# Reordering TensorE's work in the last three sample groups of a recommendation model kernel

## The chip, the cores and the metric

The kernel runs on one core of a Trainium2 chip. The metric is device time in microseconds (us), the median of several executions; lower is better. The engines are named as the profile names them: PE is TensorE's matmuls, PEld its weight loads, DVE is VectorE, ACT is ScalarE, POOL is GpSimd, SP is SyncE.

## The reference

512 samples go through a small recommendation model in float32. A bottom network of three layers turns 13 dense numbers into `x` of width 128, 26 embedding rows of width 128 are fetched for each sample, all pairs of the 27 vectors are multiplied, and a top network (479 to 1024 to 1024 to 1) ends in a sigmoid.

```python
x = relu(dense_x @ bot_w0.T + bot_b0)
x = relu(x @ bot_w1.T + bot_b1)
x = relu(x @ bot_w2.T + bot_b2)
ly = vmap(lambda W, idx: W[idx])(emb_W, lS_i)          # 26 rows for each sample
T = concatenate([x[:, None, :], transpose(ly, (1, 0, 2))], axis=1)
Z = einsum('bid,bjd->bij', T, T)
R = concatenate([x, Z[:, _LI, _LJ]], axis=1)           # 128 + 351 columns
z = relu(R @ top_w0.T + top_b0)                        # "layer 0", 479 -> 1024
z = relu(z @ top_w1.T + top_b1)                        # "layer 1", 1024 -> 1024
p = sigmoid(z @ top_w2.T + top_b2)
```

## The kernel before, in words

The samples are cut into 16 groups of 32 (`BLOCKS`), numbered m = 0 to 15. For each group the kernel does, in this order:

- POOL fetches embedding rows with indirect DMAs (L220), one call for 128 rows, 104 calls in all, in the order of the groups. An odd group has six calls, an even group seven (the seventh brings the last two tables for this group and the next). The first four (or five) calls of a group are its first half, the last two its second half.
- PE transposes the fetched rows (L399, full 128x128 tiles): `embeddings(m, 0)` and `embeddings(m, 1)`, one run of transposes for each half. ACT copies the first half to `vecs` (L235), DVE the second (L345). The very last call of the last group has a transpose of its own, `embeddings_last` (L404), and a DVE copy of its own (L350).
- PE forms the pair products (L426) in two halves, the first into the PSUM bank `zb`, the second into `spare`. ACT and DVE copy them to `zs` (L257, L357).
- PE moves the products into another order through `rr` (L496), and DVE transposes them into `r` (L363).
- Layer 0: `x_part(m)` (L436) multiplies the x part into the bank `l0`, and the main part (L508, 24 matmul records) adds `r` times its weights. ACT applies the ReLU into `h0` (L263), DVE transposes it into `h0_t` (L370).
- Layer 1 (L417) is eight steps (`layer1(m, first, end)`); each step is eight matmul records. DVE then takes the dot product with the last weights (L318, L320).

PE executes in the order in which its program is written, so this order is what decides which wait is covered by other work. The program of group m spreads the layer 1 steps of group m-1 over the places at which PE would wait for ACT or DVE. Six numbers, `held_of(m)`, say up to which step each place goes: before the second run of transposes `embeddings(m, 1)` come the steps up to held[0] (issued at L516, at the end of the program of group m-1, behind its layer 0 and `embeddings(m, 0)`), then up to held[1] ahead of the first half of the products, up to held[2] between the two halves, up to held[3] ahead of the `rr` matmuls, up to held[4] between `x_part` and layer 0, and up to held[5] behind layer 0. `HELD` holds for most groups, `HELD_LAST` for the last ones. In the last group there is one place more: the steps up to `MIDDLE` stand ahead of `embeddings_last`.

`x_part(m)` waits for ACT to have read the bank `l0` of group m-1 (`h0_act`). In the kernel before, `x_part(15)` stands at the end of group 14, ahead of `embeddings(15, 0)`.

The last group has no group behind it to fill its waits; its layer 1 runs at the end by itself (L529), in two halves, followed by the last dot products, a final matmul (L536), the sigmoid and the output DMA.

Of the kernel before, what the change touches and what calls it, by code (L numbers as in the profile page):

```python
# [7 lines left out]
ACT = mybir.ActivationFunctionType  # L8
# [31 lines left out]
DENSE, BOT0, BOT1 = 13, 512, 256  # L40
C0, C1 = BOT0 // P, BOT1 // P
W1_DMAS = 4
HELD = (0, 3, 4, 6, 6, 8)
HELD_LAST = ((2, 4, 5, 6, 6, 8), (3, 5, 5, 6, 7, 8))
MIDDLE = 4


def program(nc, idx, bot_first, bot_biases, bot_rest, top_w0x_t, top_w0z_t, top_w1_t, top_rest, emb, out):
    with ExitStack() as ctx:
# [102 lines left out]
        def shared_pairs(m):  # L152
            return [m // 2] if m % 2 == 0 else []

        def held_of(m):
            return HELD_LAST[m - BLOCKS] if m >= BLOCKS - len(HELD_LAST) else HELD

# [66 lines left out]
        @block.scalar  # L224
        def _(act):
            def relu_bias(dst, src, bias):
                nc.scalar.activation(dst, src, ACT.Relu, bias=bias).then_inc(bot_act, 1)

            def embeddings(m):
                act.wait_ge(em_mm, 2 * m + 1)  # L230
                if m == 0:
                    act.wait_ge(cleared, 1)
                if m >= BUFS:
                    act.wait_ge(z_mm, m - BUFS + 1)
                nc.scalar.activation(em_dst(m, 0), em_src(0), ACT.Copy).then_inc(em_act, 1)  # L235

            for i in range(C0 // 2, C0):
                act.dma_start(bot_a[i * Q:i * Q + DENSE, :], bot_first[i]).then_inc(bot0_in, 16)
            act.dma_start(bot_b[:, :], bot_biases).then_inc(bot1_in, 16)
            act.dma_start(bot_c[:, :], bot_rest).then_inc(bot2_in, 16)  # L240
            act.wait_ge(warm_set, 1)
            nc.scalar.activation(first_act[:, :], warm[:, 0:1], ACT.Sigmoid)
            act.wait_ge(bot1_in, 16)
            act.wait_ge(bot_mm, 1)
            relu_bias(bx0[:, 0, :], zb[:, :], bb0[:, 0:1])
            act.wait_ge(bot_mm, 3)
            relu_bias(bx0[:, 2, :], spare[:, :], bb0[:, 2:3])
            act.wait_ge(bot_mm, C0 + 1)
            relu_bias(bx1[:, 0, :], l1[0][:, :], bb1[:, 0:1])
            embeddings(0)  # L250
            act.wait_ge(bot_mm, C0 + C1 + 1)
            relu_bias(x_t[:, :], zb[:, :], bb2[:, 0:1])
            for m in range(BLOCKS):
                act.wait_ge(zh_mm, m + 1)
                if m > 0:
                    act.wait_ge(ra_mm, m)
                nc.scalar.activation(zs[:, 1:NF, 0:ZH].rearrange("p f g -> p g f"),  # L257
                                     zb[:, 0:ZH * TABLES].rearrange("p (g f) -> p g f", f=TABLES), ACT.Copy).then_inc(z_act, 1)
                act.wait_ge(l0_mm, m + 1)
                if m > 0:  # L260
                    act.wait_ge(h0_dve, m)
                if m < BLOCKS - 1:
                    nc.scalar.activation(h0[:, :], l0[:, 0:NJ], ACT.Relu).then_inc(h0_act, 1)  # L263
                else:
                    nc.scalar.activation(h0[:, 0:NH], l0[:, 0:NH], ACT.Relu).then_inc(h0_act, 1)
                    nc.scalar.activation(h0[:, NH:NJ], l0[:, NH:NJ], ACT.Relu).then_inc(h0_act, 1)
                if m < BLOCKS - 1:
                    embeddings(m + 1)
            nc.scalar.activation(first_act[:, :], warm[:, 0:1], ACT.Sigmoid)
            act.wait_ge(rest_in, 16)  # L270
            act.wait_ge(lt_mm, 1)
            nc.scalar.activation(probs[:, :], zb[0:BLOCKS, 0:Q], ACT.Sigmoid, bias=b2_col[0:BLOCKS, 0:1])\  # L272
                .then_inc(probs_done, 1)
# [110 lines left out]
        def _(pe):  # L384
# [45 lines left out]
            def x_part(m):  # L430
                if m == 0:
                    pe.wait_ge(w0x_in, 16)
                else:
                    pe.wait_ge(h0_act, m)
                for j in range(S):
                    nc.tensor.matmul(l0[j * Q:(j + 1) * Q, 0:NJ], x_t[:, m * Q:(m + 1) * Q],  # L436
                                     w0x[:, j * NJ:(j + 1) * NJ], start=True, stop=False)

            def warm_up(count):
# [26 lines left out]
            for m in range(BLOCKS):  # L466
                held = held_of(m)
                embeddings(m, 1)
                if m == BLOCKS - 1:
                    layer1(m - 1, held[0], MIDDLE)  # L470
                    embeddings_last()
                layer1(m - 1, MIDDLE if m == BLOCKS - 1 else held[0], held[1])
                pe.wait_ge(em_act, m + 1)
                pe.wait_ge(em_dve, m + 1)
                if m % 2 == 0:
                    pe.wait_ge(pair_dve, m // 2 + 1)
                if m == 0:
                    pe.wait_ge(cleared, 1)
                else:
                    pe.wait_ge(z_act, m)  # L480
                products(m, zb, 0, ZH).then_inc(zh_mm, 1)
                layer1(m - 1, held[1], held[2])
                if m > 0:
                    pe.wait_ge(zh_dve, m)
                products(m, spare, ZH, GB).then_inc(z_mm, 1)
                layer1(m - 1, held[2], held[3])

                pe.wait_ge(z_act, m + 1)
                pe.wait_ge(zh_dve, m + 1)
                if m == 0:  # L490
                    pe.wait_ge(rr_set, 1)
                else:
                    pe.wait_ge(r_dve, m)
                for a, at, k, first, end in PLACES:
                    out_a = rr[a * Q:a * Q + M, 0:P].rearrange("p (s w) -> p s w", s=S)
                    last = nc.tensor.matmul(out_a[:, :, at:at + end - first], zs[:, FC * k:FC * (k + 1), :],  # L496
                                            ident_s[:, :, first:end], start=True, stop=True)
                last.then_inc(ra_mm, 1)
                if m < BLOCKS - 1:
                    x_part(m)  # L500
                layer1(m - 1, held[3], held[4])

                if m == 0:
                    pe.wait_ge(w0z_in, 16)
                pe.wait_ge(r_dve, m + 1)
                for c in range(FC):
                    for j in range(S):
                        last = nc.tensor.matmul(l0[j * Q:(j + 1) * Q, 0:NJ], r[:, c, :, :],  # L508
                                                w0z[:, c, j * NJ:(j + 1) * NJ], start=False, stop=(c == FC - 1))
                last.then_inc(l0_mm, 1)  # L510
                layer1(m - 1, held[4], held[5])
                if m < BLOCKS - 1:
                    if m == BLOCKS - 2:
                        x_part(m + 1)
                    embeddings(m + 1, 0)
                    layer1(m, 0, held_of(m + 1)[0])  # L516

# [73 lines left out]
```

## Time and profile before

| | |
|---|---|
| median of 3 runs | 151.5 us (151.33 to 151.67) |
| the profiled execution | 151.59 us, of which the span in the trace is 149.7 us |
| PE busy | 138.0 us, 92% of the span |
| PEld busy | 80.4 us, 54% |
| POOL busy | 100.7 us, 67% |
| DVE busy | 45.6 us, 30% |
| ACT busy | 26.7 us, 18% |

A busy share tells how long records of an engine cover the span, not whether that engine sets the end; the chain of work, the waits and the order of time are needed for that. Matmul records overlap, so what a piece of PE's program costs is read as the distance between the start of its first matmul and the start of what follows.

### The profile page before, as it was taken

To read this page: it belongs to the slowest core of one execution; us is meant where nothing else is said; L and a number is where in the kernel's file an instruction comes from. 1 tells how busy PE (TensorE), PEld (TensorE's weight loads), DVE (VectorE), ACT (ScalarE), POOL (GpSimd) and SP (SyncE) were. 2 spreads that over 40 slices of the span, in tenths; PEclk is the share of its full clock that TensorE was granted. 3 is DMA by queue.
4 is the path that set the end of the run, shared out by engine and by line. 5 is a ranking of instruction groups with operands and counts; after the bars stand their busy time and mean duration, and the time that the engine had idled before them with its cause. 6 is when DMAs were issued, how large, how long until landed. Compare 5 with 4: busy or idle time off the path is not lost.

```text
span 149.7 us, 6785 instructions
## 1 busy us (share of the span) xinstructions
PE 138.0 (92%) x3100; PEld 80.4 (54%) x3100; DVE 45.6 (30%) x152; ACT 26.7 (18%) x57; POOL 100.7 (67%) x118
## 2 busy tenths in 40 slices
PE   6979978999999999999999999798989899999993
PEld 1234445656565656565656465454546465654582
DVE  3700142233323333333333232414142322323240
ACT  2400131212121212121212121102021211211010
POOL 6777777777777777777777777777777777750000
PEclk9999999999999999999999999999999999999999
DMA  3999996222222222122222212222222222220000
GB/s 88 413 367 402 398 400 213 59 56 54 57 56 58 55 57 55 55 56 58 56 54 56 58 55 56 58 53 57 55 55 56 58 58 54 57 54 3 4 4 1
DMA packets 4932, 14.65 MB, mean 98 GB/s; under 512 B 2164, under 2 KB 2164, under 8 KB 4264
## 3 DMA queue, kind: packets, MB, share of 16 engines
q0 software_dynamic: 3328, 6.82, 17.5%
q1 hardware_dynamic: 1236, 6.68, 11.6%
q10 hardware_dynamic: 340, 0.73, 1.3%
q8 instruction: 24, 0.39, 1.1%
q14 instruction: 4, 0.03, 0.1%
HBM read 14.22 MB, written 0.00 MB: 95 GB/s over the span
## 4 chain that ended last, share of the span: by engine, by line
POOL 57%; issue 19%; PE 18%; DMA 4%; DVE 1%; ACT 0%; DVEq 0%; ACTq 0%
POOL rows L220 57%; PE l L417 8%; PE l L508 3%; DMA rows<-in_emb,idx_all 2%; PE em L399 1%; DMA idx_raw<-in_idx 1%; PE l L529 1%; PE em L529 1%; PE l L436 1%; PE rr L496 1%; PE spare L426 1%; PE zb L426 1%; DVE junk L380 0%; DVE idx_cut L281 0%; ACT probs L272 0%
## 5 line engine op out<-in xcount | busy, mean ns | idle before, releaser
L220 POOL DMA_INDIRECT rows<-in_emb,idx_all x104 | 98.3, 945 | 31.9 <-issue 31.4
L417 PE MATMUL l<-w,h_t 128*32 128x256 f32 x960 | 65.7, 382 | 0.2 <-DVE h_t L370 0.2
L417 PEld LDWEIGHTS l<-w,h_t 128*32 128x32 f32 x960 | 28.1, 109 | 14.9 <-issue 2.5
L508 PE MATMUL l<-w0z,r 128*32 128x256 f32 x384 | 24.0, 383 | 2.3 <-DVE r L363 2.0
L508 PEld LDWEIGHTS l<-w0z,r 128*32 128x32 f32 x384 | 11.0, 109 | 15.3 <-DVE r L363 9.4
L399 PE MATMUL em<-ident,rows 128*128 128x128 f32 x95 | 16.1, 286 | 2.9 <-DMA rows<-in_emb,idx_all 2.9
L399 PEld LDWEIGHTS em<-ident,rows 128*128 128x128 f32 x95 | 10.2, 141 | 12.4 <-issue 8.1
L370 DVE STREAM_TRANSPOSE h_t<-h 128x256 f32<-128x256 f32 x15 | 6.7, 446 | 30.7 <-ACT h L263 30.7
L357 DVE COPY zs<-spare 128x104 f32<-128x104 f32 x16 | 5.6, 348 | 32.4 <-PE spare L426 32.4
L263 ACT ACTIVATE h<-l 128x256 f32<-128x256 f32 x15 | 5.7, 383 | 51.3 <-PE l L508 51.3
L235 ACT ACTIVATE vecs<-em 128x512 f32<-128x512 f32 x16 | 10.1, 633 | 20.1 <-PE rr L399 12.2
L257 ACT ACTIVATE zs<-zb 128x104 f32<-128x104 f32 x16 | 5.9, 366 | 30.2 <-PE zb L426 30.2
L455 PE MATMUL l<-bx,bot_c 128*128 128x512 f32 x16 | 9.8, 782 | 0.8 <-DMA bot_c<-in_bot_rest 0.8
L436 PE MATMUL l<-w0x,x_t 128*32 128x256 f32 x128 | 10.5, 385 | 0.0
L426 PEld LDWEIGHTS zb<-vecs 128*32 128x32 f32 x512 | 7.7, 111 | 4.0 <-issue 1.6
L426 PEld LDWEIGHTS spare<-vecs 128*32 128x32 f32 x512 | 8.6, 111 | 1.4
L496 PEld LDWEIGHTS rr<-ident,zs 128*24 128x24 f32 x320 | 6.2, 102 | 5.2 <-issue 3.9
L363 DVE STREAM_TRANSPOSE r<-rr 128x128 f32<-128x128 f32 x16 | 5.1, 317 | 12.4 <-PE rr L496 12.4
L426 PE MATMUL zb<-vecs 128*32 128x26 f32 x512 | 7.5, 192 | 1.0 <-DVE vecs L333 1.0
L455 PEld LDWEIGHTS l<-bx,bot_c 128*128 128x128 f32 x16 | 4.0, 255 | 7.4 <-issue 5.0
L426 PE MATMUL spare<-vecs 128*32 128x26 f32 x512 | 7.9, 192 | 0.0
L496 PE MATMUL rr<-ident,zs 128*24 128x80 f32 (+6 forms) x320 | 7.3, 210 | 0.6 <-DVE zs L357 0.5
(75 smaller groups left out, 74.3 us busy)
## 6 DMA issues: line engine op xcount, KB each, us to landing
w<-in_top_w_t SPq DMA_DIRECT2D x4, 1024.0 KB, 16.0
rows<-in_emb,idx_all POOLq DMA_INDIRECT x104, 3.4
w0z<-in_top_w0z_t SPq DMA_DIRECT2D x1, 1536.0 KB, 9.5
bot_c<-in_bot_rest ACTq DMA_DIRECT2D x1, 640.0 KB, 6.2
w0x<-in_top_w0x_t SPq DMA_DIRECT2D x1, 512.0 KB, 3.7
rest<-in_top_rest SPq DMA_DIRECT2D x1, 256.5 KB, 19.8
bot_a<-in_bot_first ACTq DMA_DIRECT2D x2, 32.5 KB
bot_a<-in_bot_first SPq DMA_DIRECT2D x2, 32.5 KB
```

Of the source, the lines that this page charges most:

```text
L220: nc.gpsimd.indirect_dma_start(rows[:, c, :], None, emb, bass.IndirectOffsetOnAxis(idx_all[:, c:c + 1], 0))\
L235: nc.scalar.activation(em_dst(m, 0), em_src(0), ACT.Copy).then_inc(em_act, 1)
L257: nc.scalar.activation(zs[:, 1:NF, 0:ZH].rearrange("p f g -> p g f"), zb[:, 0:ZH * TABLES].rearrange("p (g f) -> p g f", f=TABLES), ACT.Co ...
L263: nc.scalar.activation(h0[:, :], l0[:, 0:NJ], ACT.Relu).then_inc(h0_act, 1)
L370: nc.vector.transpose(h0_to, h0[:, :]).then_inc(h0_dve, 1)
L399: last = nc.tensor.transpose(to, rows[:, c, :], ident[:, :])
L417: last = nc.tensor.matmul(l1[m % 2][n * Q:(n + 1) * Q, 0:NJ], h0_t[m % 2][:, at, :], w1[:, at, n * NJ:(n + 1) * NJ], start=(at == 0), stop ...
L426: last = nc.tensor.matmul(to[s * Q:(s + 1) * Q, g * TABLES:(g + 1) * TABLES], v, v[:, 1:NF], start=True, stop=True)
L436: nc.tensor.matmul(l0[j * Q:(j + 1) * Q, 0:NJ], x_t[:, m * Q:(m + 1) * Q], w0x[:, j * NJ:(j + 1) * NJ], start=True, stop=False)
L455: last = nc.tensor.matmul(b[:, :], bw1[:, c, i * P:(i + 1) * P], bx0[:, c, :], start=(c == 0), stop=(c == C0 - 1))
L496: last = nc.tensor.matmul(out_a[:, :, at:at + end - first], zs[:, FC * k:FC * (k + 1), :], ident_s[:, :, first:end], start=True, stop=True)
L508: last = nc.tensor.matmul(l0[j * Q:(j + 1) * Q, 0:NJ], r[:, c, :, :], w0z[:, c, j * NJ:(j + 1) * NJ], start=False, stop=(c == FC - 1))
```

## The change

It changes the order of PE's work, and one PSUM bank.

- `HELD`: held[4] goes from 6 to 7. In groups 1 to 12 one layer 1 step moves from behind layer 0 to between `x_part` and layer 0.
- `HELD_LAST` now covers three groups. Group 13 goes from (0, 3, 4, 6, 6, 8) to (2, 4, 4, 6, 6, 8): two steps stand between its two runs of transposes. Group 14 goes from (2, 4, 5, 6, 6, 8) to (4, 5, 5, 7, 7, 8). Group 15 goes from (3, 5, 5, 6, 7, 8) to (1, 4, 4, 6, 7, 8), and `MIDDLE` from 4 to 3.
- `x_part(15)` moves from the end of group 14 to the end of group 13. So that both groups' x parts can be held at once, layer 0 of group 14 uses columns 256 to 511 of the bank `zb` in place of `l0`.
- Ahead of the first half of the products of group 15, which write `zb`, PE also waits for ACT to have read layer 0 of group 14.

```diff
-HELD = (0, 3, 4, 6, 6, 8)
-HELD_LAST = ((2, 4, 5, 6, 6, 8), (3, 5, 5, 6, 7, 8))
-MIDDLE = 4
+HELD = (0, 3, 4, 6, 7, 8)
+HELD_LAST = ((2, 4, 4, 6, 6, 8), (4, 5, 5, 7, 7, 8), (1, 4, 4, 6, 7, 8))
+MIDDLE = 3
...
+        def l0_of(m):
+            return zb[:, NJ:2 * NJ] if m == BLOCKS - 2 else l0[:, 0:NJ]
...
-                    nc.scalar.activation(h0[:, :], l0[:, 0:NJ], ACT.Relu).then_inc(h0_act, 1)
+                    nc.scalar.activation(h0[:, :], l0_of(m), ACT.Relu).then_inc(h0_act, 1)
...
-                    pe.wait_ge(h0_act, m)
+                    pe.wait_ge(h0_act, min(m, BLOCKS - 2))
                 for j in range(S):
-                    nc.tensor.matmul(l0[j * Q:(j + 1) * Q, 0:NJ], x_t[:, m * Q:(m + 1) * Q],
+                    nc.tensor.matmul(l0_of(m)[j * Q:(j + 1) * Q, :], x_t[:, m * Q:(m + 1) * Q],
                                      w0x[:, j * NJ:(j + 1) * NJ], start=True, stop=False)
...
                     pe.wait_ge(z_act, m)
+                if m == BLOCKS - 1:
+                    pe.wait_ge(h0_act, m)
                 products(m, zb, 0, ZH).then_inc(zh_mm, 1)
...
-                        last = nc.tensor.matmul(l0[j * Q:(j + 1) * Q, 0:NJ], r[:, c, :, :],
+                        last = nc.tensor.matmul(l0_of(m)[j * Q:(j + 1) * Q, :], r[:, c, :, :],
...
                 if m < BLOCKS - 1:
-                    if m == BLOCKS - 2:
-                        x_part(m + 1)
+                    if m == BLOCKS - 3:
+                        x_part(BLOCKS - 1)
                     embeddings(m + 1, 0)
                     layer1(m, 0, held_of(m + 1)[0])
```

## Rows read from the trace of the kernel before

**Rows 1.** Page, parts 1 and 2: PE, and the granted clock in 40 slices.
```profile
PE 138.0 (92%) x3100; PEld 80.4 (54%) x3100; DVE 45.6 (30%) x152; ACT 26.7 (18%) x57; POOL 100.7 (67%) x118
...
PEclk9999999999999999999999999999999999999999
```

**Rows 2.** Waits of PE from 119 us to the end: total, times, longest.
```profile
PE em L399 <- DMA rows<-in_emb,idx_all: 0.7, 1, 0.7
```

**Rows 3.** Last row fetch (timeline), a chain piece, landing time of 51 fetches.
```profile
132.67 0.94 POOL L220 DMA_INDIRECT rows<-in_emb,idx_all  x1 [0.30 <-issue]
...
116.41 3.40 DMA rows<-in_emb,idx_all
...
DMA to landing us min/median/max: 2.5/2.8/3.4
```

**Rows 4.** Timeline, group 12 into 13: start, us, engine, line, work, records [idle before].
```profile
114.06 0.44 PE L426 MATMUL spare<-vecs 128*32 128x26 f32 x30
...
115.21 0.42 PE L496 MATMUL rr<-ident,zs 128*24 128x104 f32 x18
...
116.21 1.50 PE L508 MATMUL l<-w0z,r 128*32 128x256 f32 x24
...
118.20 0.45 DVE L370 STREAM_TRANSPOSE h_t<-h 128x256 f32<-128x256 f32 x1 [2.04 <-ACT h L263]
...
118.51 0.66 PE L399 MATMUL em<-ident,rows 128*128 128x128 f32 x4
...
119.86 0.44 PE L399 MATMUL em<-ident,rows 128*128 128x128 f32 x2 [0.69 <-DMA rows<-in_emb,idx_all]
...
120.22 1.50 PE L417 MATMUL l<-w,h_t 128*32 128x256 f32 x24
```

**Rows 5.** Timeline, group 14: its first run of transposes, then from the second on.
```profile
126.78 0.66 PE L399 MATMUL em<-ident,rows 128*128 128x128 f32 x4
...
128.47 0.44 PE L399 MATMUL em<-ident,rows 128*128 128x128 f32 x2
...
128.95 0.43 DVE L345 COPY vecs<-em 128x256 f32<-128x256 f32 x1 [0.80 <-PE em L399]
...
130.43 0.61 PE L426 MATMUL spare<-vecs 128*32 128x26 f32 x30
...
131.57 0.42 PE L496 MATMUL rr<-ident,zs 128*24 128x104 f32 x18
...
132.47 1.50 PE L508 MATMUL l<-w0z,r 128*32 128x256 f32 x24
133.79 1.05 PE L417 MATMUL l<-w,h_t 128*32 128x256 f32 x16
...
134.45 0.45 DVE L370 STREAM_TRANSPOSE h_t<-h 128x256 f32<-128x256 f32 x1 [2.04 <-ACT h L263]
...
134.65 0.61 PE L436 MATMUL l<-w0x,x_t 128*32 128x256 f32 x8
135.20 0.66 PE L399 MATMUL em<-ident,rows 128*128 128x128 f32 x4
```

**Rows 6.** Timeline of PE, group 15, up to its layer 0.
```profile
135.78 1.50 PE L417 MATMUL l<-w,h_t 128*32 128x256 f32 x24
137.21 0.33 PE L399 MATMUL em<-ident,rows 128*128 128x128 f32 x1
...
138.04 0.33 PE L404 MATMUL spare<-ident,rows 128*128 128x128 f32 x1
...
138.81 0.42 PE L426 MATMUL zb<-vecs 128*32 128x26 f32 x29
...
139.09 0.45 PE L426 MATMUL spare<-vecs 128*32 128x26 f32 x30
...
140.07 0.42 PE L496 MATMUL rr<-ident,zs 128*24 128x104 f32 x18
...
140.97 1.50 PE L508 MATMUL l<-w0z,r 128*32 128x256 f32 x24
```

More of the change, by code:

```diff
@@ L262, in _ @@
                 if m < BLOCKS - 1:
-                    nc.scalar.activation(h0[:, :], l0[:, 0:NJ], ACT.Relu).then_inc(h0_act, 1)
+                    nc.scalar.activation(h0[:, :], l0_of(m), ACT.Relu).then_inc(h0_act, 1)
                 else:
-                    nc.scalar.activation(h0[:, 0:NH], l0[:, 0:NH], ACT.Relu).then_inc(h0_act, 1)
-                    nc.scalar.activation(h0[:, NH:NJ], l0[:, NH:NJ], ACT.Relu).then_inc(h0_act, 1)
+                    nc.scalar.activation(h0[:, 0:NH], l0_of(m)[:, 0:NH], ACT.Relu).then_inc(h0_act, 1)
+                    nc.scalar.activation(h0[:, NH:NJ], l0_of(m)[:, NH:NJ], ACT.Relu).then_inc(h0_act, 1)
                 if m < BLOCKS - 1:
```

## The prediction, made before the changed kernel was run

> **What bounds the kernel now.** I read four views in this order. The page says PE is busy for 92% of the span at the full granted clock, the 2.4 GHz level, throughout [rows 1]; a busy share alone doesn't say that PE sets the end. The chain of waits names POOL's row fetches up to 116.41 us, then one landing, then PE to the end. So there are two regimes: up to group 13 the rows set the pace, and behind it PE does. The list of PE's waits from 119 us on confirms it: one wait of 0.7 us for rows, in front of group 13's second run of transposes [rows 2]; the only other one stands between the last two matmuls and isn't touched. Last, the order of time shows where PE stands still between groups 13 and 15 without a listed wait: where the start of the next block lies further from the last than its records need. That is what the change is about. How much a faster PE ahead of group 13 is worth can be read too: nothing, except what it moves into that one wait.
>
> **Prices.** Two layer 1 steps take 134.65 - 133.79 = 0.86 us, so a step is 0.43; `x_part` is eight records as well, 0.43 [rows 5]. The 24 records of layer 0 take 1.32 (132.47 to 133.79). From `x_part` to a run of transposes is 0.55, so entering a run costs 0.12 [rows 5]; behind layer 1 steps it is 0.14: 137.21 - 135.78 = 1.43 for three steps [rows 6]. Up to the layer 1 step behind it a run of four costs 0.58 (135.20 to 135.78), a run of two 0.36 (119.86 to 120.22) [rows 4 to 6]; an estimate from these is 0.69 for five and 0.26 for one. The last row is fetched from 132.67 on, the calls being 1.25 apart (0.94 and 0.30 idle), and the longest landing seen is 3.40 after the start [rows 3]. By that the rows of the last call are there at 136.07, those of the one before at 134.82, those of group 15's first half at 133.57, of group 14's second half at 128.58, of its first half at 126.08.
>
> **Group 13: two steps into the wait.** Upstream, the step that moves in front of layer 0 fills what PE spends waiting for DVE's transposes of `rr`. In group 12 layer 0 starts 1.00 behind the `rr` matmuls [rows 4]; those take about 0.25, `x_part` 0.43, and a step 0.43: 1.11. So layer 0 starts at 116.32 instead of 116.21 and there is one step fewer behind it: 116.32 + 1.32 + 0.43 + 0.12 = 118.19 for the first run of group 13, 0.32 earlier than 118.51. The same gain in groups 1 to 11 is worth nothing: it ends in the wait for rows that stands in front of the later groups. In group 13 the run of four leads to 118.77; `h_t` of group 12 is ready at about 118.20 + 0.45 + 0.11 = 118.76 [rows 4], just in time. Two steps and the switch, 1.00, lead to 119.8, when the row lands anyway (116.41 + 3.40 = 119.81 [rows 3]; PE took it at 119.86). So the second run stays at 119.86 with two steps already done.
>
> From there: run of two 0.36, two steps 0.87, the two halves of the products 0.25 each, the second starting at 121.36. From the second half to the `rr` matmuls with two steps between is 1.15 (114.06 to 115.21), then 1.00 to 1.05 to layer 0 [rows 4]: 122.53 and 123.58. Layer 0 1.32, two steps 0.86, and now `x_part(15)` 0.43 and the switch 0.12: the first run of group 14 starts at 126.31. DVE's transpose of `h0`, which follows ACT, starts 134.45 - 132.47 = 1.98 behind layer 0 [rows 5], so ACT has read the bank by 125.56, so the moved `x_part`'s wait, with the transposes queued behind it, is met at 125.76; its rows are there at 126.08. In the kernel before this run started at 126.78 [rows 5] with `x_part(15)` still to do, so 126.78 + 0.43 - 126.31 = 0.90 us are gained here. If the wait for the row is not filled, these are lost.
>
> **Group 14.** Run of five 0.69, four steps and the switch 1.86: second run at 128.86, its rows at 128.58, no wait. Now only one step follows, done 0.80 behind the run's start, while DVE's copy ends at 0.48 + 0.43 = 0.91 [rows 5] and the products want about 0.1 more: a new stall of 0.2, products at 129.87, second half at 130.12. Two steps stand behind it instead of one. Before, the single step left `rr` waiting: 130.43 to 131.57 is 1.14, of which the products took 0.42 and the step 0.43, so 0.29 stood still [rows 5]; 0.17 of the 0.42 is more than the 0.25 that the products took elsewhere, a slip that I don't expect to return. Now it is 1.15 with two steps, so `rr` at 131.27 and nothing lost. Layer 0 came 0.90 behind `rr` when `rr` had waited [rows 5], and 1.00 to 1.13 when it came straight behind layer 1 steps [rows 4]; I take 1.05, a loss of 0.15. Sum: 0.29 + 0.17 - 0.20 - 0.15 = 0.11. Layer 0 at 132.32, one step behind it, first run of group 15 at 132.32 + 1.32 + 0.43 + 0.12 = 134.19, against 135.20 before [rows 5]: 1.01 ahead, and its rows were there at 133.57.
>
> **Group 15.** Run of four 0.58 to 134.77. `h_t` of group 14 is ready 134.45 + 0.45 - 132.47 = 2.43 behind the start of layer 0 [rows 5], so at 134.75, and PE can start at 134.80: there is no slack left, but no more than 0.03 lost. One step and switch 0.57, run of one 0.26, two steps and switch 1.00: the last run at 136.63, its row at 136.07 at the latest. It was at 138.04 before [rows 6], with one layer 1 step more done. The products can follow 0.77 behind it, as before (138.04 to 138.81), with one step between: 137.40; second half 137.65; two steps; `rr` at 138.81 (1.16 behind); layer 0 at 139.86, against 140.97 [rows 6]. The stall ahead of `rr` was 140.07 - 139.09 = 0.98, less 0.27 and 0.43: 0.28; 0.15 comes back ahead of layer 0, and 0.03 above: 0.10 gained. Everything from layer 0 of group 15 to the end is unchanged.
>
> The added wait of PE for ACT in front of group 15's products costs nothing: ACT is done with layer 0 of group 14 by 132.32 + 1.98 = 134.3, three us earlier. Using `zb` instead of `l0` moves no instruction and adds none.
>
> **Sum.** 0.90 + 0.11 + 0.10 = 1.11 us off the profiled execution, 151.59 (span 149.7 and 1.89 around it): 150.48. The median of the runs is 0.09 below the profiled one, so 150.4. Bounds: if the `rr` matmuls and layer 0 keep their short distances of 0.90 in groups 14 and 15 (0.30 more), the gain is 1.4; if slips like the one of 0.17 fall on this stretch twice more and `h_t` is 0.1 late twice, 0.6. Its own range is 150.1 to 150.9.
>
> **Switching between tilings.** The trace shows 0.12 to 0.14 on entering a run of transposes and about 0.15 on leaving it [rows 4 to 6]. The sentences that follow are no part of the sum. The Trainium skill, TensorEngine Tiling (Array Packing), Key Properties, says that changing the tiling mode drains the engine; that speaks against a layer 1 block between the two transpose runs of group 13. By a whole drain on each side the result would be that of the first rival below.
>
> **Rivals.**
> First, the extra split is dearer than it reads. Two switches are added in group 13. If each of the two costs a whole record, as long as that of the run of one, 0.33 [rows 6], they are 0.66 instead of 0.27, and the second run starts some 0.4 behind its row. Gain 0.7, time 150.8. For it: new switches next to a wait are priced here from runs elsewhere. Against: three kinds of run all give 0.3 in all.
> Second, the wait is not filled. If `h_t` of group 12 or the extra step in front of layer 0 delays the first two steps by 0.7 or more, they run behind the row's landing, and 0.9 shrinks to 0.2 or less: about 151.3, no change. For it: `h_t` and PE meet within 0.05 there. Against: 0.7 late is far more than any slip of that chain in rows 4 and 5.
> Third, slower: the rows become the bound again. PE wants the last row at 136.63 instead of 138.04, and behind it five steps are left to do instead of four. Each us that it lands later costs one us; all is lost from 137.7 on, and over 0.2% from 138.1 on, a landing of 5.4 us; at 138.3 the time is 152.0. For it: the trace shows only that it was there at 138.04. Against: 51 fetches landed in 3.4 us or less [rows 3].
> That the change doesn't do what it says is excluded by the order of an in-order program.
>
> **Chances.** Forecast 0.72 (150.4), first rival 0.14 (150.8), second 0.07 (151.3), third 0.07 (152.0). The range leaves out the last two, and reaches 0.2 below the lower bound, as one execution's waits are worked with here: 149.9 to 151.0. About 0.2% (0.3 us) is what a measurement can tell from no change. Faster by more than that: the first two, 0.86; within it 0.08; slower 0.06 (a part of the third ends within 0.2%).
>
> **What would show it.** In the changed kernel's order of time: group 13's second run still near 119.86 with 16 layer 1 records in front of it and a wait for rows near zero; group 14's first run near 126.3 and second near 128.9; products of group 14 waiting some 0.2 for DVE's copy; last run near 136.6; layer 0 of group 15 near 139.9, and 8.7 us from there to the end of the span. A second run of group 13 near 120.25 speaks for the first rival, steps starting behind 119.5 for the second, a row wait of PE behind 134 us for the third. The prediction is wrong if upstream groups run later than before so that group 13 starts behind 118.5, or if PE's blocks in groups 14 and 15 have stalls other than those named.

## The result, and the profile after

In its first four runs the changed kernel is slower than before: 152.74 us median (152.31 to 153.03) against 151.49 (151.33 to 151.67), a ratio of 1.0083, interval 1.0068 to 1.0098. The forecast was 150.4. In a second session with 12 runs it was 152.02 against 151.52, ratio 1.0015, interval 0.9983 to 1.0046, no difference that could be told. The second session shows why the two differ: the times lie in two clusters, four at 150.80 to 150.99 and eight at 151.98 to 153.20, and nothing between; the first four runs all lie where the upper one does. Runs more than 1.5% above the fastest of the same kernel are left out of the ratios.

The profiled execution (152.31 us, span 150.5) belongs to the upper cluster. PE is busy for 135.8 us (90%), PEld for 84.5 (56%), and the granted clock is the same in all slices, as before [rows 1]. The list of PE's waits from 60 us on, for the changed kernel (total, times, longest):

```profile
PE em L402 <- DMA rows<-in_emb,idx_all: 2.2, 5, 0.7
PE zb L513 <- issue: 1.3, 1, 1.3
PE spare L429 <- issue: 0.6, 1, 0.6
PE zb L541 <- DVE junk L383: 0.4, 1, 0.4
```

Two of the four are new [rows 2]: 1.3 us in front of group 14's layer 0 and 0.6 us in a block of products, both with the releaser "issue", which means that PE waited for nothing that the profile shows. The order of time of the changed kernel (start, us, engine, line, work, records), from layer 0 of group 12 to that of group 15:

```profile
116.36 1.49 PE L513 MATMUL l<-w0z,r 128*32 128x256 f32 x24
...
118.21 0.66 PE L402 MATMUL em<-ident,rows 128*128 128x128 f32 x4
118.83 1.07 PE L420 MATMUL l<-w,h_t 128*32 128x256 f32 x16
120.21 0.44 PE L402 MATMUL em<-ident,rows 128*128 128x128 f32 x2 [0.30 <-DMA rows<-in_emb,idx_all]
...
124.01 1.50 PE L513 MATMUL l<-w0z,r 128*32 128x256 f32 x24
...
126.74 0.66 PE L402 MATMUL em<-ident,rows 128*128 128x128 f32 x4
...
129.30 0.44 PE L402 MATMUL em<-ident,rows 128*128 128x128 f32 x2
...
130.30 0.42 PE L429 MATMUL zb<-vecs 128*32 128x26 f32 x29
...
131.84 0.43 PE L501 MATMUL rr<-ident,zs 128*24 128x104 f32 x18
...
134.03 1.50 PE L513 MATMUL zb<-w0z,r 128*32 128x256 f32 x24 [1.30 <-issue]
...
138.34 0.33 PE L407 MATMUL spare<-ident,rows 128*128 128x128 f32 x1
...
139.38 0.79 PE L429 MATMUL spare<-vecs 128*32 128x26 f32 x31
...
141.76 1.50 PE L513 MATMUL l<-w0z,r 128*32 128x256 f32 x24
```

Up to 131.84 the order runs as planned, but behind a row that comes 0.35 us later than in the kernel before: the second run of group 13 at 120.21, the run of five at 126.74 (forecast 126.31), then 129.30 (forecast 128.86). In front of layer 0 it breaks: the `rr` matmuls start at 131.84, layer 0 at 134.03, 2.19 later, where 0.90 was seen before [rows 5]. What PE's weight loads do there, in the same profile:

```profile
132.37 0.32 DVE L366 STREAM_TRANSPOSE r<-rr 128x128 f32<-128x128 f32 x1 [0.79 <-PE rr L501]
...
132.74 0.11 PEld L513 LDWEIGHTS zb<-w0z,r 128*32 128x32 f32 x1 [0.50 <-DVE r L366]
134.03 0.42 PE L513 MATMUL zb<-w0z,r 128*32 128x256 f32 x4 [1.30 <-issue]
134.03 0.15 PEld L513 LDWEIGHTS zb<-w0z,r 128*32 128x32 f32 x7 [1.19 <-issue]
```

DVE is done at 132.69, the first weight load follows at 132.74, so the data are there. Its matmul and the next load come 1.29 later. The table of stretches (us, PE, PEld, DVE, ACT, POOL busy, granted clock, DMA share, GB/s) shows neither DVE nor ACT at work in between, POOL at its row fetches, and the full clock:

```profile
132.74:134.03 1.29, 0.00 (x0) 0.11 (x1) 0.00 (x0) 0.00 (x0) 0.90 (x1) 1.00 0.19 51
```

Part 3 of the page has one queue that the forecast passed over, in both kernels alike:

```profile
q8 instruction: 24, 0.39, 1.1%
```

24 transfers of 16 KB. The trace's DMA records give the start and end of each one. In the changed kernel one runs from 131.78 to 132.68, and PE goes on 1.35 behind its end. That gave the theories of the first experiments: PE's instruction stream is refilled from memory during the run, and here too late (A); the gap is an accident of one execution (B); or the bank `zb` makes this layer 0 slow (C).

### The profile page after: what moved, and what is told of

The parts are those of the page before. It is cut to its first block, busy times and chain, and to the rows that moved or that the text cites. A ratio compares the mean times of both kernels' runs of the same rounds, so it can differ in the third digit from the quotient of the medians.

```text
span 150.5 us, 6786 instructions
## 1 busy us (share of the span) xinstructions
PE 135.8 (90%) x3100; PEld 84.5 (56%) x3100; DVE 44.1 (29%) x152; ACT 26.7 (18%) x57; POOL 100.7 (67%) x118
## 4 chain that ended last, share of the span: by engine, by line
POOL 57%; issue 20%; PE 17%; DMA 4%; DVE 1%; ACT 0%; DVEq 0%; ACTq 0%
POOL rows L223 57%; PE l L420 7%; DMA rows<-in_emb,idx_all 2%; PE l L513 2%; PE em L402 1%; DMA idx_raw<-in_idx 1%; PE l L534 1%; PE em L534 1%; PE zb L513 1%; PE spare L429 1%; PE zb L429 1%; PE l L439 1%; PE rr L501 0%; PE zb L439 0%; DVE idx_cut L284 0%
## 5 line engine op out<-in xcount | busy, mean ns | idle before, releaser
L420 PE MATMUL l<-w,h_t 128*32 128x256 f32 x960 | 68.7, 383 | 0.2 <-DVE h_t L373 0.2
L420 PEld LDWEIGHTS l<-w,h_t 128*32 128x32 f32 x960 | 29.7, 109 | 14.7 <-issue 2.1
L513 PE MATMUL l<-w0z,r 128*32 128x256 f32 x360 | 22.8, 380 | 0.1
L513 PEld LDWEIGHTS l<-w0z,r 128*32 128x32 f32 x360 | 12.3, 110 | 8.0 <-DVE r L366 2.6
L439 PE MATMUL l<-w0x,x_t 128*32 128x256 f32 x120 | 9.7, 384 | 0.0
L429 PE MATMUL spare<-vecs 128*32 128x26 f32 x512 | 8.9, 193 | 0.7 <-issue 0.6
L501 PEld LDWEIGHTS rr<-ident,zs 128*24 128x24 f32 x320 | 6.8, 102 | 3.7 <-issue 2.1
L348 DVE COPY vecs<-em 128x256 f32<-128x256 f32 x15 | 6.3, 423 | 4.6 <-PE em L402 4.6
```

The lines of the kernel that those rows point to most:

```text
L348: nc.vector.tensor_copy(em_dst(m, 1), em_src(1)).then_inc(em_dve, 1)
L420: last = nc.tensor.matmul(l1[m % 2][n * Q:(n + 1) * Q, 0:NJ], h0_t[m % 2][:, at, :], w1[:, at, n * NJ:(n + 1) * NJ], start=(at == 0), stop ...
L429: last = nc.tensor.matmul(to[s * Q:(s + 1) * Q, g * TABLES:(g + 1) * TABLES], v, v[:, 1:NF], start=True, stop=True)
L439: nc.tensor.matmul(l0_of(m)[j * Q:(j + 1) * Q, :], x_t[:, m * Q:(m + 1) * Q], w0x[:, j * NJ:(j + 1) * NJ], start=True, stop=False)
L513: last = nc.tensor.matmul(l0_of(m)[j * Q:(j + 1) * Q, :], r[:, c, :, :], w0z[:, c, j * NJ:(j + 1) * NJ], start=False, stop=(c == FC - 1))
```

## The experiments

The runs of one session share the runs of the kernel before, and each is given with its own ratio. "Lower" below counts the runs at 151.3 us or less.

**1. The changed kernel again.** No edit.

> The changed kernel once more, for a second profile. In its first profile PE stood still for 1.3 us between the first weight load and the first matmul of group 14's layer 0, in which nothing was waited for, and the transfer on the instruction queue that came at 131.78 to 132.68 us had ended 1.35 us before PE went on. Theory A (PE's instruction stream is refilled too late at this place): the gap is there again, within some tenths of the same place and of the same length, and the time is 152.3 to 153.0. Theory B (an accident of that execution): no gap there, and a time of about 151. Theory C (layer 0 in bank zb is slow): the gap is there again, and no transfer on the instruction queue ends shortly before its end.

152.02 us, a little below the 152.3 to 153.0 of theory A, in the two clusters above (4 of 12 lower). In its profile (upper cluster) the gap is there again, 0.79 us long, behind the same first weight load of group 14's layer 0; the transfer ended 1.35 before PE went on, as in the first profile. A second gap, 0.51 us on the weight loads of group 15's products, ends 1.49 behind another transfer. So it is no accident of one execution (theory B), though the lower cluster suggests that it isn't in every one.

**2. Another bank for group 14's layer 0.**

```diff
-            return zb[:, NJ:2 * NJ] if m == BLOCKS - 2 else l0[:, 0:NJ]
+            return spare[:, NJ:2 * NJ] if m == BLOCKS - 2 else l0[:, 0:NJ]
...
                 pe.wait_ge(last_in, 16)
+                pe.wait_ge(h0_act, BLOCKS - 1)
...
-                if m == BLOCKS - 1:
-                    pe.wait_ge(h0_act, m)
                 products(m, zb, 0, ZH).then_inc(zh_mm, 1)
```

> The changed kernel with group 14's layer 0 in the upper half of the bank spare instead of zb; ACT's reading of it is waited for ahead of the very last transpose instead of ahead of the products. Theory C (the bank zb makes layer 0 of group 14 slow): the gap of 1.3 us goes and the time falls to 151.0 to 151.5. Theory A (late refill): the bank is nothing to it, the same gap and 152.3 to 153.0, within 0.3 of the changed kernel.

152.30 (3 of 12 lower; ratio 1.0028, 1.0001 to 1.0054). The gap stays, in `spare` now:

```profile
132.86 0.11 PEld L512 LDWEIGHTS spare<-w0z,r 128*32 128x32 f32 x1 [0.50 <-DVE r L366]
134.04 0.54 PEld L512 LDWEIGHTS spare<-w0z,r 128*32 128x32 f32 x12 [1.07 <-issue]
```

Theory C, the bank, falls.

**3. The same work, further on in PE's stream.** Small matmuls on zeros near the start, with no use but to fill places, n = 16, 24, 32, 48, 52 or 58, each two weight loads and two matmuls, so 64, 96, 128, 192, 208 or 232 instructions:

```diff
             warm_up(1)
+            for _ in range(n):
+                nc.tensor.matmul(em[0][0:Q, 0:Q], warm[:, 0:Q], warm[:, 0:Q], start=True, stop=True)
             pe.wait_ge(bot2_in, 16)
```

> The changed kernel with 16 matmuls of 32x32 on zeros ahead of the bottom network's second layer, which are 64 more instructions on PE (32 weight loads, 32 matmuls), about 2 us of work in the time when PE waits for weights; the rows set the pace long after it. Everything behind is the same, but each instruction stands 64 places later in PE's stream. Theory A (late refill): the borders of the refills fall on other instructions, the gap in front of group 14's layer 0 moves, shrinks or goes, and the time changes by 0.3 to 1.5 us, down to 150.7 if no refill is late in the tail. Theories B and C: no change of time, the gap stays where it is if it is the bank's.

> As the run with 64 more instructions, with 128. Theory A (late refill): again other borders, a time between 150.7 and 153 that differs from the others by more than their spread, and in each of the four profiles every unexplained gap of PE behind 119 us ends 1.2 to 1.5 us behind the end of a transfer on the instruction queue. Theories B and C: as the changed kernel.

64 more: 150.91 (10 of 12 lower; ratio 0.9972, 0.9953 to 0.9990). 128 more: 151.10 (7 of 12 lower; 0.9997, 0.9972 to 1.0021). Both profiles are of the lower cluster and have no gap in front of a layer 0. The work behind them is the same, only its place in the stream differs, and the executions of 12 above 151.3 went from 8 to 2 (64 more) and to 5 (128 more; by itself that could be chance). That all three kernels reach the same floor, 150.8, says that the order itself isn't slow.

**4. The same delay without the instructions.**

```diff
-            warm_up(1)
+            warm_up(2)
             pe.wait_ge(bot2_in, 16)
```

> The changed kernel with one more warm-up matmul of 128x512 in the place of the 16 small ones: about as much time there, but 4 instructions instead of 64. Theory A (late refill): borders hardly move, so the two clusters of the changed kernel stay, 150.8 to 151.0 and 151.9 to 153.2, with a third or fewer of the executions in the lower one and a median near 152.2. Rival D (later or busier start): as with the 64 instructions, 10 of 12 executions at 150.8 to 151.1.

The second large warm-up matmul adds 1.7 us at the start, the 16 small ones 1.9. 151.89 (3 of 12 lower; 1.0014, 0.9988 to 1.0039): both clusters, so it isn't the added time. This run also fixes the place. Two weight loads and two matmuls more stand in front, and the gap begins two loads earlier in the work: it now falls between the seventh and the eighth load of `x_part`.

```profile
132.21 0.16 PEld L439 LDWEIGHTS zb<-w0x,x_t 128*32 128x32 f32 x7
134.16 0.11 PEld L439 LDWEIGHTS zb<-w0x,x_t 128*32 128x32 f32 x1 [1.79 <-issue]
```

**5. The kernel before with 64 more, and HELD by itself, both ways.** The edits are those above and

```diff
-HELD = (0, 3, 4, 6, 7, 8)
+HELD = (0, 3, 4, 6, 6, 8)
```

in the changed kernel, and its reverse in the kernel before.

> The kernel before with the same 64 instructions more on PE near the start. Theory A (late refill, and where it strikes is a matter of where the borders of PE's instruction stream fall): the order before has places of its own; with other borders its time may stay at 151.5 or gain a second cluster 0.5 to 2 us above it; it doesn't fall below 151.2, for it lost no more than 0.2 us to refills. Rival D (the extra matmuls themselves make the kernel faster, by the clock or by a shift against the rows): it falls by 0.5 or more, as the changed kernel did with them.

> The changed kernel with HELD as before: in groups 1 to 12 the step stands behind layer 0 again, the tail is that of the change. The number of instructions ahead of each point of the tail stays. Theory A: both clusters stay; the lower one lies 0 to 0.35 above that of the changed kernel, as group 13's first run of transposes starts 0.3 later and two steps no longer fit whole into the wait for the row: 150.9 to 151.2, the upper one 152 to 153.4. Rival E (the step in front of layer 0 is what costs): one cluster at 150.8 or lower.

> The kernel before with HELD changed alone: one step in front of layer 0 in groups 1 to 13, the old tail. The prediction's reading (the rows set the pace up to group 13): nothing gained up to there; group 13 itself gains at its layer 0, 0.3 us, so 151.2, if no refill comes late. Theory A allows for a second cluster above. Rival E: it is slower than before by 0.5 or more in all executions.

The old order with 64 more: 152.02 (none of 12 lower, up to 153.44; 1.0048, 1.0021 to 1.0074), so 64 more don't help every order. That the old order has bad places of its own would explain it, but the profile, one of the faster executions at 151.65, has no late block in the tail, so this isn't shown. The new tail with the old HELD: 152.34 (1 of 12 lower; 1.0041, 1.0017 to 1.0065), the gap at the same count of instructions; the step in front of layer 0 isn't what costs. The old tail with the new HELD: 151.46 (151.03 to 151.89; 0.9992, 0.9972 to 1.0012), no change; 151.2 was expected for it.

**6. What delays the refill: the row fetches?** The changed kernel and the kernel before without the six fetches of group 15, whose samples then use group 14's rows:

```diff
-            for m in range(BLOCKS):
+            for m in range(BLOCKS - 1):
                 for h in range(2):
...
-                pe.wait_ge(row_in[2 * m + h], 16 * len(cols))
+                if m == BLOCKS - 1:
+                    cols = [c - FULL for c in cols]
+                else:
+                    pe.wait_ge(row_in[2 * m + h], 16 * len(cols))
...
-                pe.wait_ge(last_in, 16)
-                nc.tensor.transpose(spare[:, 0:P], rows[:, LAST, :], ident[:, :]).then_inc(last_mm, 1)
+                nc.tensor.transpose(spare[:, 0:P], rows[:, LAST - FULL, :], ident[:, :]).then_inc(last_mm, 1)
```

> The changed kernel without the six row fetches of group 15; its transposes read group 14's rows instead, so the embedding rows of the last 32 samples are left out of the computation. PE's instruction stream is one wait shorter, otherwise the same. Question: is it the row fetches that delay the refill? If so (theory A1) the refill ahead of group 14's layer 0 begins by 129, not at 131.4 to 131.8, the gap goes, and nearly all executions lie at 150.4 to 151.0. If the delay is in PE's own sequencing (theory A2) the refill begins near 131.5 as before and both clusters stay.

> The kernel before without the six row fetches of group 15 (its last 32 samples use group 14's rows). The rows are no bound behind group 13 by the prediction's reading, and before loses little to refills: 151.2 to 151.5, no more than 0.3 below the kernel before. If it falls by more, rows or their traffic cost time in the tail that the prediction didn't see.

The changed order: 151.67 (3 of 12 lower; 0.9981, 0.9953 to 1.0008), both clusters, its profile with the gap. Its DMA view from 131.8 to 132.8 us shows the transfer by itself (all packets, then the queue with packets, MB, share):

```profile
DMA packets 1, 0.02 MB, mean 16 GB/s; under 512 B 0, under 2 KB 0, under 8 KB 0
...
q8 instruction: 1, 0.02, 5.5%
```

It began at 131.85, as late as with the fetches beside it (131.35 to 131.78). So rows don't delay it. The old order without them: 151.50 (0.9992, 0.9971 to 1.0013): no time that could be measured is lost to the rows of group 15 there, as expected.

**7. Where is the worst place?**

> The changed kernel with 192 more instructions on PE near the start (48 matmuls of 32x32). Five profiles of the changed order have the gap at the same count of PE instructions, whatever stands there, and all such gaps are 256 instructions apart, so a block of 256 was late. By theory A what matters is how much time PE needs from the start of one block to that of the next. With 192 more, a block starts just behind PE's wait ahead of group 14's products and holds both product halves, the rr matmuls, x_part and layer 0: 3.7 us of work against about 5 in the changed kernel and 6 with 64 more. So this is the worst place: no execution in the lower cluster, all of them at 152.5 to 154.5. If only the number of executions in each cluster changes at random, or the small matmuls help by themselves, it is 150.8 to 152.5 as the others.

> The changed kernel with 96 more instructions on PE near the start (24 matmuls). Theory A: the block that holds the first product half starts 32 instructions earlier in the work than with 64 more; the work from block to block near group 14 takes 5.5 to 6.5 us, as with 64 and 128 more. Median 150.8 to 151.2, at least half of the executions at 151.0 or less.

192 more: 150.84, 11 of 11 within 150.76 to 150.98, ratio 0.9949 (0.9929 to 0.9969). By its ratio it is the fastest kernel of the study and not the slowest: my expectation was wrong. 96 more: 151.56 (4 of 12 lower, but spread evenly up to 152.60; 1.0002, 0.9972 to 1.0032), wrong as well. How much work a block holds doesn't decide by itself. In the profile with 192 more the transfer comes at the same time, 131.32 to 132.54, but the block that it brings is needed only behind layer 0, and the list of PE's waits from 119 us on has one line:

```profile
PE zb L543 <- DVE junk L383: 0.4, 1, 0.4
```

**8. A block that starts just behind or just ahead of PE's long wait,** with 208 and 232 more.

> The changed kernel with 208 more instructions near the start (52 matmuls of 32x32). Theory A2: the refill asked for at the start of a block is put off when PE's instruction side stands in a long wait (1.8 us ahead of group 14's products) just then, and comes when that ends. Here the block's start lies some 10 instructions behind that wait, so nothing is put off: one cluster, 150.8 to 151.0, the refill near 131.3. Theory A3 (what matters is how much work a block holds): the block is as dense as with 192 more, the same result. Chance (no rule): a mix of clusters.

> The changed kernel with 232 more instructions near the start (58 matmuls). Only 24 instructions from the one with 208 more, but now the block's start lies some 14 ahead of the wait. Theory A2: most executions have the refill put off to 131.3 to 131.8, and the next block is needed 24 instructions further into layer 0 than in the changed kernel, 0.6 us later; so two clusters, the upper one 0.4 to 0.9 above the lower: 150.8 to 151.0 and 151.3 to 151.8. Theory A3: as with 208 more, one cluster at 150.8 to 151.0.

208 more: 151.01 (9 of 12 lower, three at 151.88 to 152.09; 0.9982, 0.9962 to 1.0002). 232 more: 151.74 (4 of 12 lower, the other eight at 151.46 to 152.66; 1.0003, 0.9978 to 1.0028). The direction is that of theory A2, but it called for none late with 208 and got three, and with 232 the upper executions reach 152.66 and not 151.8, so it isn't shown. What did come as worked out is the place: with 232 more, 24 short of 256, the gap moves 12 weight loads and 12 matmuls into layer 0:

```profile
132.93 0.58 PEld L515 LDWEIGHTS zb<-w0z,r 128*32 128x32 f32 x13 [0.50 <-DVE r L366]
134.23 0.36 PEld L515 LDWEIGHTS zb<-w0z,r 128*32 128x32 f32 x9 [0.72 <-issue]
```

All gaps in front of or in group 14's layer 0, by count. "Loads" is the number of weight loads that PE had begun in that execution, counted in the trace; "gap" runs from the start of the last of them to that of the next; "transfer" is the last one on the instruction queue ahead of PE's next start.

```
kernel                     loads ahead   gap us   transfer us        PE on, behind its end
changed, first profile     2743          1.29     131.78 to 132.68   1.35
changed, second            2743          0.79     131.63 to 132.50   1.35
other bank                 2743          1.17     131.35 to 132.53   1.51
one more warm-up           2743          1.90     131.35 to 132.71   1.45
new tail, old HELD         2743          0.72     132.28 to 133.32   1.37
without group 15's rows    2743          1.37     131.85 to 132.72   1.38
232 more                   2871          0.83     131.50 to 132.94   1.29
```

Six profiles of five kernels stop at the same count whatever the work there is, and the sixth kernel 128 loads further. 128 loads and 128 matmuls are 256 instructions. In five of these profiles (the two of the changed kernel, other bank, old HELD, 232 more) the next late block shows too, in or just behind group 15's products: 125 loads, 126 matmuls and 5 semaphore instructions further on, 256 again. And 24 transfers of 16 KB became 25 with 192 instructions more. Together with the 1.3 to 1.5 us behind a transfer this is what shows theory A: PE's stream comes in blocks of 256, and at this border the block was late. Why it came late is not shown.

**9. What the order is worth with late blocks out of the way.**

> The kernel before with the same 192 instructions more. If the gain over before (150.84 against 151.61) is the new order's, this stays at 151.3 or above. If the small matmuls near the start give it (rival D), it falls to 150.8 to 151.0.

> The changed kernel with 192 more instructions and HELD as before (the step behind layer 0 in groups 1 to 12). The prediction's step: group 13's first run of transposes starts 0.32 later, so its two steps end 0.3 behind the landing of the row: 151.1 to 151.2, against 150.84. If the row lands later than 119.86 in most executions (three profiles had it at 120.2), less is lost: 150.9 to 151.0. Rival: nothing is lost, 150.84.

The old order with 192 more: 151.16 (151.00 to 151.73, 11 runs; 0.9973, 0.9955 to 0.9992), between the two outcomes expected. So some 0.4 of the 0.8 us between the fastest kernel and before is this place in the stream, which suits the old order too, and 0.3 (151.16 to 150.84, two sessions) is the order's. The new tail with old HELD, in the same session as the old order: 150.78 from 5 runs (0.9962, 0.9949 to 0.9976), 0.38 below it. It was expected at 151.1 to 151.2, as the forecast counted 0.3 for the step in front of layer 0.

> The changed kernel with 192 more instructions once more. If their place keeps the late refill out of the tail: 150.8 to 150.95 median, at most one execution of 12 above 151.3, the interval of the ratio to before wholly below 0.998. If the first session was luck: a quarter or more of the executions near 152.

> The same with HELD as before, beside it on the same chip. The prediction's 0.3 for the moved step: 151.1. What five executions showed: within 0.1 of the run beside it.

In the last session: 150.96 (150.78 to 151.17, 5 runs; 0.9949, 0.9935 to 0.9963) and 151.16 (150.97 to 151.21, 5 runs; 0.9952, 0.9938 to 0.9966), with before at 151.82. The gain of 0.5% with 192 more holds. The two HELDs stood side by side only here: 0.20 us for the new one, with overlapping spreads, where the forecast had 0.3 and the two medians of different sessions (150.84 and 150.78) had nothing. What the moved step is worth stays open between 0 and 0.2 us.

## Why the prediction was wrong

**The step that failed** is that PE's blocks in the tail have no stalls but those named. The forecast summed PE's time between waits and took for granted that PE's instructions are there. In the changed kernel's two profiles the block that starts with the second weight load of group 14's layer 0 is not, and 12 of its 16 executions lie in the upper cluster: 1.29 us in the first profile, and 0.34 more in group 15's products (0.79 instead of 0.45 for the block at 139.38 [rows 6]). No rival had this. It isn't the whole miss: with 192 more, without the late block, the new order gains 0.3 to 0.4 us over the old one and not 1.1; that is group 13's part below, and it goes back to the same transfers. In the kernel before, the same border falls 16 weight loads further on in group 14's layer 0 (its first load is number 2727 there, 2743 in the changed kernel), and in its profile that block's transfer came at 128.60 to 129.56, three us ahead of need. One number spoke for looking: the 24 transfers in part 3 of the page.

Stage by stage, from the start of one layer 0 to the next. In the kernel before, that of group 13, which stands in no row above, is this:

```profile
124.48 1.50 PE L508 MATMUL l<-w0z,r 128*32 128x256 f32 x24
```

The changed kernel with 192 more, groups 13 to 15:

```profile
121.63 0.57 PE L429 MATMUL spare<-vecs 128*32 128x26 f32 x30
122.27 1.10 PE L420 MATMUL l<-w,h_t 128*32 128x256 f32 x16
123.16 0.44 PE L503 MATMUL rr<-ident,zs 128*24 128x104 f32 x18
...
124.06 1.50 PE L515 MATMUL l<-w0z,r 128*32 128x256 f32 x24
...
130.62 0.67 PE L429 MATMUL spare<-vecs 128*32 128x26 f32 x30
...
131.13 1.08 PE L420 MATMUL l<-w,h_t 128*32 128x256 f32 x15
132.00 0.43 PE L503 MATMUL rr<-ident,zs 128*24 128x104 f32 x18
...
132.90 1.50 PE L515 MATMUL zb<-w0z,r 128*32 128x256 f32 x24
...
140.31 1.50 PE L515 MATMUL l<-w0z,r 128*32 128x256 f32 x24
```

Layer 0 of its group 12 begins at 116.54; the old order with 192 more has 116.47, 124.10, 132.31 and 140.82. The new order holds no late block here. The old one holds a small one in group 13's `rr` matmuls, which go on 1.44 behind the transfer of 120.36 to 121.92, so that layer 0 comes 1.23 behind them (122.87 to 124.10) where it was 1.00 [rows 4]:

```profile
122.84 0.31 PEld L498 LDWEIGHTS rr<-ident,zs 128*24 128x24 f32 x11 [0.31 <-issue]
123.36 0.16 PEld L498 LDWEIGHTS rr<-ident,zs 128*24 128x24 f32 x9 [0.21 <-issue]
```

```
us                        12 to 13   13 to 14   14 to 15   sum
kernel before               8.27       7.99       8.50     24.76
forecast                    7.26       8.74       7.54     23.54
changed kernel              7.65      10.02       7.73     25.40
changed, 192 more           7.52       8.84       7.41     23.77
old order, 192 more         7.63       8.21       8.51     24.35
```

**Group 13, forecast 0.90: wrong in size and in kind.** The wait of 0.7 was taken from one execution, as the landing of a row fetch [rows 2, 3]. It is a refill's too. In that execution's DMA records the call brings 16 packets of 4 KB: fifteen begin between 118.06 and 118.25, the last at 118.74, and only that one lands at 119.81, the others by 118.89. The transfer on the instruction queue, one packet of 16 KB, runs from 117.40 to 118.75. With all 16 there by 118.89 PE would hardly have waited: its run of four ends at 119.17. In the changed kernel it runs to 119.08; the last packet begins at 119.07 and lands at 120.16, which is the 0.35 us above. All 20 profiles divide in this way. In the ten with a transfer under way when the call's packets begin, PE's second run starts 1.11 to 1.25 behind its end. In the other ten all 16 packets begin by 118.71, and the last landing on record is at 119.60 or before. That the late packet and the transfer stand on the same DMA engine is inferred from these times; the trace doesn't name the engine. So how long the wait is depends on when a refill comes, and added instructions change it as they change the gap. In the old order with 192 more there was no listed wait at all: six transposes from 118.77 on and layer 1 at 119.64.

```profile
116.47 1.50 PE L510 MATMUL l<-w0z,r 128*32 128x256 f32 x24 [0.22 <-DVE r L363]
117.79 1.05 PE L417 MATMUL l<-w,h_t 128*32 128x256 f32 x16
118.77 0.94 PE L399 MATMUL em<-ident,rows 128*128 128x128 f32 x6
119.64 0.64 PE L417 MATMUL l<-w,h_t 128*32 128x256 f32 x8
```

Where the row is early, the split has nothing to fill: 7.52 against 7.63, of which some 0.2 is the late block shown above, so nothing is gained, not 0.9. The first run at 118.21 (forecast 118.19) and the 0.62 to layer 1 (forecast 0.58, `h_t` just in time) came as worked out; it was the base of the sum that held in one kind of execution only.

**Groups 14 and 15: right in the sum, by some luck.** Forecast 8.74 + 7.54 = 16.28, measured 8.84 + 7.41 = 16.25 without a late block. Two terms were mis-sized and nearly cancel. Layer 0 came 0.90 behind the `rr` matmuls in groups 13, 14 and 15, not 1.05. And the slip that wasn't expected to return did: from the second half of the products to layer 1 was 0.64 in group 13 (121.63 to 122.27) and 0.50 in group 14 (130.62 to 131.12, the first layer 1 record), where 0.25 was summed. In group 13 that makes the stage 7.52 instead of 7.26. What the slip is stays open. The new stall of 0.2 in front of group 14's products is there: second run at 129.30, products at 130.30, 1.00 later, of which the run and the one step are 0.80. From the last transpose of group 15 to its second half of products is 1.04, before 1.05 [rows 6]. `x_part(15)` moved without a wait, the bank `zb` costs nothing (experiment 2), and the added wait appears in no list of waits.

**The switches.** Four transposes and the change back took 0.62 in the profiled execution (118.21 to 118.83) and 0.60 in 136.50 - 135.90, against 0.58 before [rows 5, 6]. The Trainium skill, TensorEngine Tiling (Array Packing), Key Properties, says that changing the tiling mode drains TensorE; the trace agrees that a change costs time, about 0.3 us for a run in and out. It isn't two whole records, so the first rival is out. The second rival (the wait isn't filled) isn't what happened either: in the changed kernel's profile both steps were done before the row came, with 0.30 of the wait left, and with 192 more there was no wait to fill. The third, rows as the bound behind 134 us, is out: the only listed waits there are the block in the products and the last matmul's.

**The range.** The lower cluster of the changed kernel, 150.80 to 150.99, lies in 149.9 to 151.0, though above the 150.4 of the forecast; the median doesn't, because the range held no cost of getting the instructions.

## What to carry to other kernels

Where an engine with a long unrolled program stands still with the releaser "issue", look at the instruction queue's transfers before blaming the last edit: an edit that reorders or adds instructions also moves the borders in the work behind it, and a gain of some tenths can vanish in one late block. To tell an order from its place in the stream, time it with a few idle instructions added in front, several amounts, and look at the single runs and not at the median alone. And a wait for a DMA in one profile is one draw, and may be a refill's doing; look whether an instruction transfer ends just ahead of the landing, and price what fills the wait by several executions.

## What the runs showed of the hardware

- PE's instructions came in transfers of 16 KB (24, or 25 with 128 to 232 instructions more), one for each 256 weight loads, matmuls and semaphore instructions, as late blocks stood 256 apart; each lasted 0.9 to 1.6 us. Where it stood for one, PE went on 1.3 to 1.5 us behind its end (the seven profiles listed). How long ahead a transfer begins differs from execution to execution: for the same block 128.60 in the kernel before, 130.82 in the one with only HELD changed. What decides that is open. It isn't group 15's row fetches (131.85 without them), and a long wait of PE at the moment of asking isn't the whole of it (three late with 208 more).
- An instruction transfer is one packet of 16 KB, and one of the 16 packets of a row fetch began only at its end. In the kernel before fifteen packets began at 118.06 to 118.25 and the sixteenth at 118.74, where the transfer ended (118.75); it landed at 119.81, the rest by 118.89. PE took the rows 1.11 to 1.25 us behind the transfer's end in all ten profiles with one under way at that point.
- The lowest ratio is that of the changed order with 48 small matmuls on zeros near the start: 150.84 and 150.96 in two sessions, 0.9949 of before in both.
